# Scores of a wide attention as 64-row products on alternating partition halves, in place of products with block-diagonal keys

## What was changed

The block-diagonal tile, its memsets, its copies and its semaphore go. For each head there is one product of 64 rows (that head's channels, in the upper or the lower half of the partitions) by 64 keys, read straight from `kT_all`; even heads (upper partitions) write one bank of `ps_s`, odd heads (lower partitions) the other, in turn. All scores of a tile now stand between the first four and the second four transposes. The heads lie in `ps_s` in another order, so that the subtraction puts them back in order as it writes `sm`.

```diff
-        kbd = [m.sb(f"kbd{i}", [P, 8, 2, KEYS]) for i in range(2)]
...
-            nc.gpsimd.memset(vbd[:, :, :, :], 0.0)
-            for i in range(2):
-                last = nc.gpsimd.memset(kbd[i][:, :, :, :], 0.0)
-            last.then_inc(zeroed, 1)
+            nc.gpsimd.memset(vbd[:, :, :, :], 0.0).then_inc(zeroed, 1)
...
-                    if p == 1:
-                        pe.wait_ge(k_ready, b + 1)
...
-                    if live(t, 1):
-
-                        nc.tensor.matmul(ps_s[:, half * 512:(half + 1) * 512].rearrange("p (h k) -> p h k", k=KEYS),
-                                         ident_b, neg[:, bass.ds(t - 1, 1), :].broadcast_to([P, 8, KEYS]),
-                                         start=True, stop=False, skip_group_check=True)
-                        for j in range(4 * half, 4 * half + 4):
-                            last = nc.tensor.matmul(ps_s[:, j * P:(j + 1) * P], qT[1 - p][:, j, :],
-                                                    kbd[((r - 1) % 4) // 2][:, j, :, :].rearrange("p a b -> p (a b)"),
-                                                    start=False, stop=j % 4 == 3, skip_group_check=True)
-                        if half == 1:
-                            last.then_inc(s_done, 1)
+                    if live(t, 1) and half == 0:
+
+                        keys = slice((t - 1) // TPB * KEYS, ((t - 1) // TPB + 1) * KEYS)
+                        for e in range(2):
+                            nc.tensor.matmul(ps_s[:, e * 512:(e + 1) * 512].rearrange("p (j k) -> p j k", k=KEYS),
+                                             ident_b, neg[:, bass.ds(t - 1, 1), :].broadcast_to([P, 8, KEYS]),
+                                             start=True, stop=False, skip_group_check=True)
+                        for j in range(8):
+                            for e in range(2):
+                                rows = slice(64 * e, 64 * e + 64)
+                                last = nc.tensor.matmul(ps_s[:, e * 512 + j * KEYS:e * 512 + (j + 1) * KEYS],
+                                                        qT[1 - p][rows, j, :], kT_all[rows, j, keys],
+                                                        start=False, stop=j == 7, skip_group_check=True)
+                        last.then_inc(s_done, 1)
...
-                if live(t, 0) and p == 0:
-
-                    wait(act, s_done, t - 2)
-                    for half in range(2):
-                        rows = slice(64 * half, 64 * half + 64)
-                        last = nc.scalar.activation(kbd[r // 2][rows, :, half, :], kT_all[rows, :, ds(b, KEYS)], ACT.Copy)
-                    last.then_inc(k_ready, 1)
...
-                    nc.vector.tensor_tensor(sm[(r - 1) % 4][:, :, :], s3,
-                                            mx[1 - p][:, :].unsqueeze(2).broadcast_to([P, HEADS, KEYS]), ALU.subtract)\
+                    split = dict(e=2, k=KEYS)
+                    nc.vector.tensor_tensor(sm[(r - 1) % 4][:, :, :].rearrange("p (j e) k -> p e j k", e=2),
+                                            ps_s[:, :].rearrange("p (e j k) -> p e j k", **split),
+                                            mx[1 - p][:, :].rearrange("p (e j) -> p e j", e=2).unsqueeze(3)
+                                            .broadcast_to([P, 2, HEADS // 2, KEYS]), ALU.subtract)\
                         .then_inc(sub_done, 1)
```

More of the change, by code:

```diff
@@ L1197, in attend_wide @@
         ps_o = m.ps("ps_o", 512)
-        (bias_added, zeroed, k_ready, v_ready, vw_done, vw_ready, q_done, qT_ready, s_done, sub_done, exp_done,
+        (bias_added, zeroed, v_ready, vw_done, vw_ready, q_done, qT_ready, s_done, sub_done, exp_done,
          den_ready, p_ready, t_done, pT_ready, o_done, x_done) = (m.sem(n) for n in (
-             "bias_added", "zeroed", "k_ready", "v_ready", "vw_done", "vw_ready", "q_done", "qT_ready", "s_done",
+             "bias_added", "zeroed", "v_ready", "vw_done", "vw_ready", "q_done", "qT_ready", "s_done",
              "sub_done", "exp_done", "den_ready", "p_ready", "t_done", "pT_ready", "o_done", "x_done"))
```

## The program it belongs to

```python
def _L1_xattn_ref(q_hidden_inputs, k_hidden_inputs, v_hidden_inputs, mask, wq, bq, wk, bk, wv, bv, wo, bo):
    q = jnp.einsum('bsd,hdk->bhsk', q_hidden_inputs, wq) + bq[None, :, None, :]
    k = jnp.einsum('bsd,hdk->bhsk', k_hidden_inputs, wk) + bk[None, :, None, :]
    v = jnp.einsum('bsd,hdv->bhsv', v_hidden_inputs, wv) + bv[None, :, None, :]
    scores = jnp.einsum('bhsk,bhtk->bhst', q, k) / jnp.sqrt(jnp.float32(DK))
    scores = jnp.where(mask[:, None, :, :], scores, NEG_INF)
    attn = jax.nn.softmax(scores, axis=-1)
    out = jnp.einsum('bhst,bhtv->bhsv', attn, v)
    ...
    return out @ wo + bo
x = x + _L1_xattn_ref(_layernorm(x, axis=-1), ctx_1024, ctx_1024, mask_BxSxS2_bk1, ...)
```

## The kernel as it stood

| what | value |
|---|---|
| time, median of 3 runs (lowest, highest) | 1381.95 us (1380.59, 1382.33) |
| profiled execution: its own time / its span | 1384.74 us / 1382.9 us |
| TensorE matmul busy, whole span | 1123.2 us (81%) |
| VectorE / ScalarE / GpSimd busy, whole span | 885.1 / 682.9 / 580.6 us |
| this attention's steps | about 437 to 576 us of the span |
| TensorE busy in 467 to 497 us | 15.00 us of each 15.00 us |
| VectorE / ScalarE busy in 467 to 482 us | 10.79 / 7.87 us of 15.00 us |
| granted clock of TensorE, 437 to 557 us | 1.00 (the 2.4 GHz level) |
| products for scores (L1263), 437 to 572 us | 256, mean 275 ns |
| mask products (L1259), 437 to 572 us | 32, mean 379 ns |
| copies into `kbd` (L1304), 437 to 572 us | 16, mean 623 ns, always two in a row |

### One profiled run, no edit

How to read it: one execution, slowest core, us unless ns; L and a number is a source line. 1 busy time by engine, 2 the same in 40 slices (tenths; PEclk the granted TensorE clock), 3 DMA queues, 4 the chain that set the end, 5 groups by cost and what they waited for, 6 DMA issues and landing times. The chain is left out here.

```text
span 1382.9 us, 22930 instructions
## 1 busy us (share of the span) xinstructions
PE 1123.2 (81%) x6768; PEld 884.3 (64%) x6768; DVE 885.1 (64%) x2078; ACT 682.9 (49%) x1275; POOL 580.6 (42%) x587
## 2 busy tenths in 40 slices
PE   5978899979978999719994687299377599999997
PEld 2655467758865899617883355177256387878785
DVE  6757866735553778565665587367474766777675
ACT  3556565555535545344552465157234254555553
POOL 3306845610001324461332433536182276767664
PEclk9998899987999999959997897589586699999998
DMA  8999100000011200031112820122420243443443
GB/s 198 226 213 186 27 1 2 1 1 1 0 40 54 86 1 13 20 124 43 48 41 67 214 69 24 41 75 63 155 95 1 79 127 109 125 118 124 118 122 99
DMA packets 112631, 108.98 MB, mean 79 GB/s; under 512 B 16757, under 2 KB 81916, under 8 KB 112530
## 3 DMA queue, kind: packets, MB, share of 16 engines
q1 hardware_dynamic: 106562, 98.34, 29.1%
q0 software_dynamic: 4544, 8.47, 1.8%
q10 hardware_dynamic: 1424, 0.92, 0.2%
HBM read 74.44 MB, written 34.16 MB: 79 GB/s over the span
## 5 line engine op out<-in xcount | busy, mean ns | idle before, releaser
L3154 POOL TENSOR_TENSOR e_h<-e_h,e_gate 128x512 f32<-128x512 f32 x128 | 188.0, 1485 | 136.4 <-DVE e_h L3206 89.3
L3211 DVE TENSOR_TENSOR e_h_low<-e_h,e_h_high 128x512 fp32r<-128x512 f32 x132 | 118.0, 894 | 76.1 <-ACT e_h_high L3141 75.9
L3141 ACT ACTIVATE e_h_high<-e_h 128x512 fp32r<-128x512 f32 x132 | 83.5, 633 | 99.0 <-POOL e_h L3154 91.3
L2610 POOL DMA_INDIRECT sorted_y<-zT,e_zb x78 | 75.8, 971 | 129.8 <-DVE zT L2768 116.6
L3206 DVE TENSOR_TENSOR e_h<-e_s,e_ps_b 128x512 f32<-128x512 f32 x132 | 89.3, 677 | 12.7 <-ACT e_s L3126 8.5
L550 POOL DMA_INDIRECT sorted<-w_rows,w_index x64 | 71.7, 1120 | 55.2 <-DVE w_index L456 25.5
L3126 ACT ACTIVATE e_s<-e_ps_a 128x512 f32<-128x512 f32 x132 | 77.8, 589 | 30.4 <-PE e_ps_a L2202 27.6
L1791 DVE TENSOR_REDUCE u_mx<-u_ps_s 128x2 f32<-128x512 f32 (+1 forms) x96 | 64.8, 686 | 33.7 <-PE u_ps_s L1649 32.2
L1209 POOL MEMSET t_vbd<- 128x1024 f32 x1 | 1.0, 957 | 156.8 <-POOLq L1144 156.8
L1224 POOL TENSOR_TENSOR t_sm<-t_sm,t_den 128x1024 f32<-128x1024 f32 x16 | 30.4, 1902 | 82.3 <-DVE t_den L1352 82.3
L2200 PE MATMUL e_ps_y<-e_h_high,ed_low 128*128 128x512 f32 x132 | 53.0, 401 | 8.3 <-DVE e_y L3215 5.4
(11 more groups left out here) (605 smaller groups left out, 3512.0 us busy)
## 6 DMA issues: line engine op xcount, KB each, us to landing
e_gate<-gates_by_expert SPq DMA_DIRECT2D x256, 128.0 KB, 3.1
sorted<-blank SPq DMA_DIRECT2D x2, 8775.0 KB, 71.4
a_q<-q_part SPq DMA_DIRECT2D x24, 256.0 KB, 6.8
w_raw<-in_L1w SPq DMA_DIRECT2D x24, 256.0 KB, 4.2
e_zb<-sorted SPq DMA_DIRECT2D x78, 65.0 KB, 1.9
w_rows<-sorted_y SPq DMA_DIRECT2D x16, 256.0 KB, 4.8
q_part<-a_q_parts SPq DMA_DIRECT2D x8, 256.0 KB, 4.2
q_part<-w_q_parts SPq DMA_DIRECT2D x8, 256.0 KB, 6.3
```

Source lines behind the costliest of these rows:

```text
L2610: nc.gpsimd.indirect_dma_start(out=y_dram, out_offset=bass.IndirectOffsetOnAxis(ap=at, axis=0), in_=y[j % NY][:, :], in_offset=None, bound ...
L3141: nc.scalar.activation(h_parts[k % 3][0][:, :], h[k % 3][:, :], ACT.Copy).then_inc(high_ready, 1)
L3154: nc.gpsimd.tensor_tensor(h[c % 3][:, :], h[c % 3][:, :], gate[pair % SLOTS][:, :], ALU.mult)\
L3211: nc.vector.tensor_tensor(h_parts[k % 3][1][:, :], h[k % 3][:, :], h_parts[k % 3][0][:, :], ALU.subtract).then_inc(low_ready, 1)
```

## Measured

Run time stayed within half a per cent, down by 0.35%.

The changed kernel took 1376.18 us (median; 1371.83 to 1381.34) beside 1381.77 us for the kernel before (1377.35 to 1386.18). The ratio is 0.9965, 95% interval 0.9953 to 0.9977: faster by 0.35%, about 4.8 us (1381.77 x 0.0035), and by 3.2 to 6.5 us at the ends of the interval. The medians themselves differ by 5.6 us. Single executions of one kernel lie up to 9.5 us apart, so most of what follows is read from stretches of the profile, which repeated to within 0.1 us where a kernel was profiled twice.

The account below looks back on a forecast made before the run. TensorE was taken to set the pace in layer 1's attention. Shape changes of +6.1 us less 7.5 us of waits (6.4 for pT, 1.1 for vbd) gave -1.4 us, so 1380.5 us, range 1374 to 1389.

Parts of the forecast that it names:

- Sixteen couples: Layer 1 attention, a tile's scores on TensorE: couples step at about 0.11 us, set by weight load; score arithmetic moves about zero.
- Changing the shape: Layer 1 attention, TensorE going to half-height products and back: 0.19 us each way, 16 tiles x 0.38 = +6.1 us.
- 6.4 us of TensorE's waits for `pT`: Layer 1 attention: of 9.2 us of these waits, 6.4 us go with ScalarE's key copies and the new order.
- 1.1 us for `vbd`: Layer 1 attention: TensorE's wait for the block-diagonal values goes too, 1.1 us of the -7.5 us.
- a term that the sum put at nothing: End of layer 1's attention: the longest pT wait, 2.8 us after the last scores, stays; no clock effect was priced.
- Slower, if the freed waits only turn into waits for VectorE: Layer 1 attention: shape changes cost their 6.1 us, freed waits become VectorE waits, 1388 us; chance of slower 0.27.
- The subtraction in another order and the dropped memsets: Layer 1 attention: reordering the subtraction as it writes `sm` and dropping the block-diagonal tile's memsets, priced at zero.

## Looking back

### Why the prediction was right, and where its sum was not

The forecast was 1380.5 us, 1.4 us faster than before, within 1374 to 1389 us, with a chance of 0.33 for faster and 0.40 for the same. Measured were 1376.18 us, 0.9965 of before (0.9953 to 0.9977), about 4.8 us less. Direction and range held; the gain was forecast 3.4 us too small. The main cause of the gain is that TensorE, which sets the pace, waits less for ScalarE: the new order and the missing key copies together take 6.53 us off the time up to the last softmax of this attention, and the half-height products take 3.90 us of that back. The other half of the gain, 2.69 us, is that TensorE's low clock at the attention's end falls at a place where it costs nothing. Both stretches are read from profiles: from the start of this attention to its last softmax (132.97 us before, 130.34 us after), and from there to the next block (18.71 us before, 16.02 us after).

- The new order, all scores of a tile ahead of the second transposes: -4.14 us up to the last softmax, measured with this alone put into the kernel before (132.97 to 128.83 us).
- No key copies on ScalarE: another -2.39 us, measured by giving them to GpSimd (to 126.44 us).
- Half-height products: +3.90 us from there to the changed kernel's 130.34 us. With full-height products in the changed kernel, which need no block-diagonal keys but compute other scores, the stretch is 4.27 us shorter.
- The clock behind the last softmax: -2.69 us (18.71 to 16.02 us). Filling TensorE's gaps with idle products in the kernel before gave -2.82 us at the same place and left the rest alone.

Sum: -4.14 - 2.39 + 3.90 - 2.69 = -5.3 us, beside the 3.2 to 6.5 us of the measured interval.

Step by step:

- Sixteen couples (an upper and a lower half-height record that start together) cost what sixteen full records did, and the narrower columns give nothing: right. 32 half-height records took 2.00 us up to the last end, 16 full ones 1.95 us. With 32 instead of 64 columns, half of each head's scores left out, they took 1.98 us. Upper and lower do run at once: with all upper products first, the 32 records took 3.39 us and the kernel 1405.1 us.
- Changing the shape, from products of 128 rows to products of 64 rows and back, costs 0.19 us in and 0.19 us out, 16 x 0.38 = +6.1 us: the mechanism was right, the size too large. The shorter steady step rose from 7.55 to 7.85 us, and over all tiles 4.27 us were lost, 0.27 us a tile. The figure came from layer 3, where 128-row products were followed by 64-row ones and those by products of 8 rows, which is not the same pair of changes; whether that makes the difference is not shown.
- 6.4 us of TensorE's waits for `pT` (the transposed softmax, which ScalarE copies) and 1.1 us for `vbd` (the block-diagonal values, which ScalarE makes) go, -7.5 us: nearly right. The 6.4 us are gone, and the 1.1 us too. But the wait at the router's transposes grew from 0.9 to 1.7 us, and short waits of the weight loads for `vbd` came up, 1.0 us in total. With full-height products in the changed kernel, and so without the change of shape, the last softmax came 6.9 us earlier than before (132.97 to 126.07 us).
- What failed is a term that the sum put at nothing: TensorE's clock behind the longest wait, 2.8 us for `pT` at the end, which was to stay as it was. Behind that wait TensorE ran at the 1.2 GHz level in the kernel before, 0.50 granted from 571 to 576 us, with VectorE idle. In the changed kernel the same wait is 1.74 us, the low clock falls behind an earlier gap, from 561 to 565 us, and 2.69 us are saved. The forecast had no reason for this half of the gain, so that it came in the direction of the forecast is luck. With the gaps filled in both kernels, and so without the low clock, the changed kernel is 2.64 us ahead (148.86 and 146.22 us to the next block), where the forecast said 1.4 us.
- Slower, if the freed waits only turn into waits for VectorE, 1388 us: happened for 0.8 us only. TensorE's wait for VectorE's subtraction went from 0.9 to 0.7 us, its wait for the router's rows, which VectorE makes, from 0.9 to 1.7 us.
- The subtraction in another order and the dropped memsets change nothing: right. The subtraction takes 1.225 us in both kernels, and the first mask product starts 5.2 us behind the attention's start in both.

Left open: why the clock falls behind the first gap in some kernels and behind the second in others. Gap lengths don't sort them: behind a gap of 1.73 us at the router's transposes it fell in the changed kernel, behind one of 1.88 us at the same place it held in the kernel whose keys GpSimd makes, and fell behind the next gap of 2.80 us. With the order alone it fell behind both, 1.91 and 1.75 us.

### What to carry to other kernels

When a change touches several things, take the order of the work as a suspect of its own: here moving the same full-height products ahead of a wait gave a time that can't be told from the whole rewrite's (0.9957 beside 0.9965 of before), and the half-height products, which gave the change its name, cost 4 us. Half-height products on alternating halves keep pace with full ones only while they alternate, and going to them and back has a price (0.30 us a tile here). Set it against what they save elsewhere: here 3.90 us were paid to be rid of key copies that cost 2.39 us, and making the keys on the idle GpSimd was the better way. At the end of a pipelined stage look at the granted clock beside the waits: in the kernel before, a gap of 2.8 us cost another 2.8 us behind it, and idle products in that gap (eleven) and in the one ahead of it (four) took that back.

### What the runs showed of the hardware that was not expected

- A low clock can be free: from 561 to 565 us the changed kernel ran at 0.57 granted, and with the gaps filled and the clock at 1.00 the last softmax came at the same 130.34 us; VectorE was busy for 3.85 of these 4.00 us. In the kernel before, some 7 us at that level came later, the first five of them with VectorE idle, and cost 2.8 us.
- The clock can fall without a gap: in the one profile of the kernel with all upper half-height products of a tile ahead of the lower ones, it went to 0.57 from 488.5 to 492 us, behind 30.5 us at 1.00 in which TensorE was busy for 30.45 us.
- The place where the clock fell was the same in two profiles of each kernel, to within a microsecond of the attention's own time, though the attention began 0.7 us apart in one pair and 0.8 us apart in the other.
- A record with half the rows and half the columns and no partner on the other half costs 0.10 us, nearly the 0.11 us of a full fp32 record of 128 by 128.
